# Moving four SBUF tiles of a split-precision attention kernel to other address offsets

**Profile.** How to read it: one execution, slowest core, us unless ns; L and a number is a source line. 1 busy time by engine, 2 the same in 40 slices (tenths; PEclk the granted TensorE clock), 3 DMA queues, 4 the chain that set the end, 5 groups by cost and what they waited for, 6 DMA issues and landing times.

```text
span 247.9 us, 5498 instructions
## 1 busy us (share of the span) xinstructions
PE 243.1 (98%) x2003; PEld 241.3 (97%) x2003; DVE 162.9 (66%) x385; ACT 156.1 (63%) x400; POOL 119.7 (48%) x102
## 2 busy tenths in 40 slices
PE   7999999999999999999999999999999999999994
PEld 7999999999999999999999999999999999999994
DVE  3266767766676677666667776676677666666664
ACT  4545566667766666677666667766666677665673
POOL 2471466554446665444566644445665444462220
PEclk9999999999999999999999999999999999999999
DMA  7900434355454435455453454444535455433203
GB/s 228 367 7 0 128 113 156 139 167 154 169 146 133 176 103 162 149 160 169 125 155 106 168 152 149 169 155 141 135 121 168 143 163 172 129 125 119 97 31 141
DMA packets 32714, 35.26 MB, mean 142 GB/s; under 512 B 4016, under 2 KB 19632, under 8 KB 32688
## 3 DMA queue, kind: packets, MB, share of 16 engines
q1 hardware_dynamic: 32256, 34.75, 43.9%
q10 hardware_dynamic: 432, 0.17, 0.3%
HBM read 18.65 MB, written 16.25 MB: 141 GB/s over the span
## 4 chain that ended last, share of the span: by engine, by line
PE 98%; DVE 0%; issue 0%; DVEq 0%
PE o_ps L279 37%; PE v_ps L279 19%; PE s_ps L279 19%; PE t_ps L279 18%; PE v_ps L362 1%; PE o_ps L273 1%; PE v_ps L402 1%; PE s_ps L273 1%; PE v_ps L357 0%; DVE o_sb L746 0%; PE t_ps L347 0%; DVEq L31 0%; PE o_ps L418 0%; DVE idle_in L616 0%
## 5 line engine op out<-in xcount | busy, mean ns | idle before, releaser
L246 POOL TENSOR_TENSOR a_l<-a_keys,a_h 128x512 fp32r<-128x512 f32 x30 | 38.9, 1297 | 102.2 <-ACT a_h L489 102.2
L494 ACT ACTIVATE e_nat<-s_ps,exp_bias 128x256 f32<-128x256 f32 x64 | 29.8, 471 | 67.0 <-DVE exp_bias L604 67.0
L258 POOL TENSOR_TENSOR x_h<-x_col,zeros 128x512 fp32r<-128x512 f32 x31 | 40.1, 1294 | 14.2 <-DMA x_col<-in_x_columns 7.4
L590 DVE STREAM_TRANSPOSE a_blocks<-a_cut 128x512 f32<-128x512 f32 x30 | 21.3, 712 | 34.9 <-ACT a_cut L504 34.9
L260 POOL TENSOR_TENSOR x_l<-x_col,x_h 128x512 fp32r<-128x512 f32 x31 | 40.5, 1305 | 2.4
L570 DVE SCALAR_TENSOR_TENSOR x_l<-o_ps,rT,x_h 128x256 fp32r<-128x256 f32 x64 | 28.0, 479 | 14.6 <-ACT x_h L474 14.6
L504 ACT ACTIVATE a_cut<-e_nat,neg_alpha_p,r_den 128x256 f32<-128x256 f32 x60 | 32.8, 594 | 7.1 <-DVE r_den L608 7.1
L474 ACT ACTIVATE x_h<-o_ps,rT 128x256 fp32r<-128x256 f32 x64 | 26.9, 473 | 4.3 <-PE o_ps L279 1.4
L577 DVE SCALAR_TENSOR_TENSOR t_l<-t_ps,h0T,t_h 128x256 fp32r<-128x256 f32 x64 | 28.0, 480 | 2.1 <-ACT t_h L480 1.8
L480 ACT ACTIVATE t_h<-t_ps,h0T 128x256 fp32r<-128x256 f32 x64 | 26.1, 458 | 1.4 <-PE t_ps L279 1.4
L279 PE MATMUL v_ps<-wv_h,x_h 128*128 128x258 f32 x128 | 26.0, 284 | 0.2
(11 more groups left out here) (104 smaller groups left out, 519.0 us busy)
## 6 DMA issues: line engine op xcount, KB each, us to landing
x_col<-in_x_columns SPq DMA_DIRECT2D x32, 256.0 KB, 3.1
out<-o_sb SPq DMA_DIRECT2D x31, 256.0 KB, 3.3
a_dram<-a_blocks SPq DMA_DIRECT2D x30, 256.0 KB, 2.0
a_keys<-a_dram SPq DMA_DIRECT2D x120, 64.0 KB, 2.0
wv_in<-in_wv_rows SPq DMA_DIRECT2D x2, 256.0 KB, 5.8
wk2T_in<-in_wk_columns SPq DMA_DIRECT2D x1, 257.0 KB, 4.8
we_in<-in_we_rows SPq DMA_DIRECT2D x1, 256.0 KB, 3.1
wp_in<-in_wp_rows SPq DMA_DIRECT2D x1, 256.0 KB, 4.2
```

Source lines behind the costliest of these rows:

```text
L246: nc.gpsimd.tensor_tensor(a_l[:, i % 2].rearrange("p k (s b j) -> p (k s) b j", s=ST, b=QB), keys_of(i), a_h[:, i % 2].bitcast(F32).rearra ...
L258: nc.gpsimd.tensor_tensor(x_h[:, j % 2], x_col[:, j % NX], zeros[:], ALU.add).then_inc(xh_done, 1)
L494: last = activation(e_nat[:, s, :], s_ps[:, s, :], ACT.Exp, bias=exp_bias[:, s:s + 1], accum_out=den[:, s:s + 1])
```

**Old kernel.**

- time, median of 3: 249.75 us (249.72 to 249.88)
- profiled execution, its own time: 250.15 us
- span of the profile: 247.9 us
- TensorE (PE) busy: 243.1 us, 2003 matmuls
- VectorE (DVE) busy: 162.9 us
- ScalarE (ACT) busy: 156.1 us
- GpSimd (POOL) busy: 119.7 us
- DMA: 35.26 MB, mean 142 GB/s
- granted TensorE clock: 9 tenths or more in all 40 slices

**Reference program.**

```python
# first residual
u = gelu(cond @ W_proj + b_proj)
x = x + (u @ W_u)[:, None, :] + x @ W_e
# second residual: X1e is cond broadcast over the 256 rows
Q2 = x @ Wq2 + bq2;  K2 = x @ Wk2 + bk2
V  = concat([X1e, x]) @ Wv + bv
A2 = Q2 @ K2.T * s;  A1 = (X1e @ Wq1 + bq1) @ (X1e @ Wk1 + bk1).T * s
x  = x + (softmax(A2) - alpha * softmax(A1)) @ V
```

**Modification.** The tiles of t (high and low) and of Wv2 (high and low) are moved to other offsets in SBUF by unused tiles ahead of and behind them, and each row of Wv2 is padded from 258 to 384 elements; the matmuls still read 258. Counted modulo 512 bytes, the moving operand's offset in a partition minus the stationary operand's is then 160 in `scores` (x1 minus t) and in `values` (Wv2 minus x1), as it is in the three other products. No instruction is added or removed, and no operand's shape changes.

```diff
-    VN = D + 2
+    VN, VS = D + 2, D + P
...
         h_l = sb("h_l", [P, DT, D], F32R)
-        wv_h = sb("wv_h", [P, DT, VN], F32R)
-        wv_l = sb("wv_l", [P, DT, VN], F32R)
+        gap_ahead_of_wv = sb("gap_ahead_of_wv", [P, 80])
+        wv_h = sb("wv_h", [P, DT, VS], F32R)
+        wv_l = sb("wv_l", [P, DT, VS], F32R)
+        gap_behind_wv = sb("gap_behind_wv", [P, 64])
...
         x1_l = sb("x1_l", [P, 2, DT, S], F32R)
+        gap_ahead_of_t = sb("gap_ahead_of_t", [P, 88])
         t_h = sb("t_h", [P, 2, DT, S], F32R)
         t_l = sb("t_l", [P, 2, DT, S], F32R)
+        gap_behind_t = sb("gap_behind_t", [P, 40])
...
                     last = split_product(v_ps[:, k, 0:VN],
-                                         [(x1_h[:, n, c, c0], wv_h[:, c, :]) for c in range(DT)]
-                                         + [(x1_h[:, n, c, c0], wv_l[:, c, :]) for c in range(DT)]
-                                         + [(x1_l[:, n, c, c0], wv_h[:, c, :]) for c in range(DT)])
+                                         [(x1_h[:, n, c, c0], wv_h[:, c, 0:VN]) for c in range(DT)]
+                                         + [(x1_h[:, n, c, c0], wv_l[:, c, 0:VN]) for c in range(DT)]
+                                         + [(x1_l[:, n, c, c0], wv_h[:, c, 0:VN]) for c in range(DT)])
```

**Effect.** The edit hardly moved the run time (-0.45%).

The changed kernel takes 248.59 us (248.50 to 249.08) beside 249.74 us before: the ratio is 0.9955 with a 95% interval of 0.9943 to 0.9966, so 1.15 us or 0.46% faster.

What follows compares the result with a forecast made beforehand. TensorE, busy 98% of the span, was taken to bound the kernel. Scores and values gaining 0.03 us per element over 32 elements gave 1.0 us (248.8 us), weighed to about 0.5 us: 249.2 us, range 248.2 to 249.9 us.

Steps and rivals of the forecast that it cites:

- What bounds the kernel: TensorE bounds the kernel end to end, busy 98% of the span; in the steady loop only the spacing of matmuls counts.
- The terms of the sum: Steady loop: scores gain 0.01 us and values 0.02 us per element, 1.0 us over 32 elements, giving 248.8 us.
- The step that failed: Rows of x1 have the offset yet need 1.43 us like scores, so it may explain nothing; gain weighed to 0.5 us.
- The rival: New offsets of t and Wv2 collide in SBUF with stationary loads or other engines' accesses: 0.6 us slower, 250.4 us; slower 0.08.

**Why the prediction was right in its direction and its range, and where its steps missed.**

**What bounds the kernel: right.** TensorE makes up 98% of the chain before and 96% after, so only the spacing of matmuls could count, and it did: the steady element went from 7.140 to 7.100 us with no wait of TensorE in either trace, and over 28 elements of the loop 1.07 of the 1.15 us were gained (249.74 to 248.59 us).

**The main cause.** TensorE starts the same matmuls a little closer together, because their spacing depends on where the moving operand lies against the stationary operand, modulo 512 bytes, and on the matmuls ahead. "Offset" is that difference. With all other engines idle, 256-column matmuls at the old offset of `scores`, 0, came every 119.7 to 119.9 ns, and at the new one, 160, every 117.2 ns. The 60 matmuls of an element on constant data, with no semaphores, took 7.140 us at the offsets of before and 7.100 us at those of after, as in the loop. Moving the same tiles by whole multiples of 512 bytes left the time at 249.70 us beside 249.73. The two halves of the change carry about the same: with t moved alone the kernel took 249.32 us and an element 7.123, with Wv2 moved and padded alone 249.30 us and 7.120, both beside 249.73 us and 7.140.

**The terms of the sum: two were mis-sized, three were missing.** The prediction compared the 12 matmuls of each product before and, if the offset mattered, gave `scores` 0.01 us and `values` 0.02 us an element, 1.0 us in all. Measured, `scores` gained 0.025 and `values` 0.007 us an element. The other three products, which the prediction held fixed, moved as well: rows of x1 -0.020, queries -0.008, mix +0.019. So the total of 0.040 us came near the 0.03 of the sum by luck: the two terms together were 0.032 with their shares the other way round, and the three missing ones almost cancel (-0.009).

**The step that failed** was reading a product's pace as a property of its own offset. The prediction noted that rows of x1 already had the offset 160 and were still as slow as `scores` (1.43 us), took this as a sign that the offset might explain nothing, and so weighed 1.0 us down to about 0.5 and forecast 249.2 us, half of the gain that came. But the pace of rows of x1 hangs on `values` ahead of them too: with Wv2 alone moved and padded, and nothing of their own, they fell from 1.427 to 1.405 us. What ran just before decides even within one layout: on constant data with all products at offset 192, the 12 matmuls of `scores` took 1.360 us in the first element and 1.413 in those that followed. Padding the rows of Wv2 was enough for the Wv2 part (7.120 us an element in the constant-data sequence, the gain being in `values`), and moving Wv2 without padding gave 7.133. The move of Wv2 from offset 352 to 160 is worth nothing for `values` by itself: 120.2 ns a matmul at 352 and 120.3 at 160 with 258 columns.

**The rival: other engines' accesses or new collisions, 250.4 us, did not come.** VectorE, ScalarE, GpSimd and the DMAs have no part in the steady spacing: the 60 matmuls alone, on constant data, took the same to within 1 ns in every product, in each of five layouts that ran both ways. The Trainium skill, "SBUF — State Buffer", section "SBUF: two separate sides", says that TensorE never waits on another engine's SBUF port. By that rule the steady spacing stays as it is, and these runs agree (7.140 us an element with the others working, 7.140 without). The rival's other half, the new offsets against the stationary loads, is the kind of effect that was measured, but with the other sign: the one loss, 0.019 us in `mix`, came in a product whose own offset had not changed.

**What stays open.** Why the offset matters is not shown, nor how one product passes its state on to the next. The runs show that both happen with TensorE alone at work, and that the result repeats to 1 ns. Nor did a run shift both operands of a product together by a part of 512 bytes, so that the difference counts, and not the place of each, is supported but not isolated: `scores` with its operands at 0 and 192 and `mix` with 192 and 384 both reached 113.3 ns a matmul at the difference of 192. What the padding does was not taken apart either: it moved the second row of each part of Wv2 by 8 bytes modulo 512 and the low part by 32. With t alone moved two element times alternated (7.111 and 7.136 us), so even the same sequence can meet its next turn in another state.

**What to carry to other kernels.**

When TensorE is busy all the time, read the spacing of matmul starts product by product: a few ns over what the same shape takes elsewhere can be operand placement, and gap tiles that add no instruction can win it back. Do not budget it product by product, as a moved tile changes the pace of the products behind it: here the whole sequence, run on constant data, gave the loop's time to 1 ns an element, while offsets measured alone promised 240 to 243 us for all products at 192, which took 247.8. Take the total of an element as the measure, and a shift by a whole 512 bytes as the control.

**What the runs showed of the hardware.**

- Back-to-back 128x128 by 256-column fp32r matmuls at the granted clock of 1.00 (2.4 GHz) came every 113.9 to 120.2 ns, each group at one offset between its operands. The 32-byte steps nearly repeat after 256 bytes, except 192 (113.9) against 448 (117.8).
- The Trainium skill, "TensorE: Matmul & The Clock Gate", section "Step-by-step: what each phase is for", holds that the moving operand and the weights have independent SBUF read ports, so that loading the next weights takes nothing from the running matmul. Here the spacing of matmuls that each load new weights went from 119.7 ns at offset 0 to 113.9 at 192, with nothing changed but where the weights lie, so in this case the running matmuls do not go untouched by it, and the measurement decides. Where the two meet is not shown.
- The same page of the Trainium skill, section "Back-to-back issue gap", gives an isolated gap of N / 2.4 + 2.5 ns, an estimate of 109.2 ns for 256 columns. No stretch of 12 matmuls here reached it; the best was 113.3 ns each, at offset 192.
- One offset can hold two paces, on the same addresses: at 192, `scores` took 113.3 ns a matmul in the first element of a constant-data stretch and 117.8 from the second on.
